# First stage of a gated block: products 5 to 7 ahead of the bias rows, bias additions ahead of the maxima

## Chip, cores and metric

One Trainium2 chip; the kernel runs on all 8 of its cores at once, each on its own part of the output. The metric is device time in microseconds of the slowest core. Lower is better.

## The reference

The model adds four gated blocks to `x`: a cross block, a quantised feed-forward, an attention block and a mixture of experts. What this text is about is the end of the first block and the start of the second:

```python
x = x + tanh(g_xattn[0]) * L0_xattn(layernorm(x), ctx, W, b)     # x W1 + mean(ctx) W2 + b
x = x + tanh(g_ffn[0])  * L0_ffn(layernorm(x), w_gate, w_up, w_down)

def L0_ffn(x, w_gate, w_up, w_down):
    x  = act_qdq(x)              # scale = max(|x|)/32767 over ALL of x; round, clip
    up = act_qdq(x @ lpbq_dequant(w_up).T)
    gate = act_qdq(x @ lpbq_dequant(w_gate).T)
    ...                          # sigmoid, two more act_qdq, then w_down

def lpbq_dequant(w):             # blocks of 32: s = max(|w|)/7; clip(round(w/s), -8, 7) * s
```

The scale of `act_qdq` needs the largest magnitude of the whole normalised `x`, all 8 batches of 256 rows, before one element can be quantised.

## The kernel before

Each core computes the first block for all 8 batches (16 tiles of 128 x 256), since the scale needs all of them. A batch `b` is two tiles. Its steps, by engine:

- TensorE: `a_turn(b)` transposes x, `a_product(b)` multiplies by the weight into banks 2 to 4 in turn. A matmul over the context's sums (`csum`, L1344) gives the bias rows; after VectorE has split them into a high and a low part, 16 small matmuls with selection rows (L1354, "the selection") spread them over 128 partitions, for even batches into banks 6 and 7, for odd ones into banks 0 and 1. `warm(n, bank)` issues matmuls whose result nobody reads. Products 5 and 6 stand between the sums' matmul and the selection, product 7 behind the selection.
- VectorE: `a_product_in(b)` (L580) forms `xc` from the product and x. The bias chain (L602 to L610) prepares the bias rows. `a_largest(b)` adds the bias of an even batch out of PSUM (L619) and takes the largest magnitude of each row (L623), one after the other; for odd batches it only takes the largest. `weight_clip(0, wg)` (L532) clips the gate weight, `gate_weight_value(h)` (L639) multiplies a third of it by its scales. At L659 it multiplies the rows' largest values by the reciprocal roots and keeps the greatest.
- ScalarE: `bias_out(i)` (L1059) copies the odd batches' bias rows into SBUF, four copies; `squares(b)` (L1070) sums squares of `xc`; `weight_round` adds the magic number 12582912 to the gate weight so that it rounds, and `weight_integer(0, wg)` (L1037) takes it off again after the clip.
- GpSimd: `add_bias(i)` (L416) adds the bias of the four odd batches; `rstd_of` (L422, L380) forms reciprocal roots from the sums of squares for batches 0 to 3, 4 and 5, and 6 and 7.

Order is that of the lines of each engine, with semaphore waits between engines. Behind the largest value (`largest(1, ...)`, a matmul that spreads it over the partitions, and L652), VectorE scales and rounds x (`x_quant`, L671), TensorE transposes it (`f_turn`, L1280), ScalarE takes the magic number off into the high part `xqh` (`x_high`, L1090), and VectorE forms the low part `xql` (`x_low`, L675: "the subtraction"). The gate weight is transposed in three halves (`weight_turn`, banks `WG_BANK`), split likewise (L1083, L537) and multiplied: `g_product(j, m)` issues 6 matmuls per 512 columns (L1274, L1433). From then on the products fill TensorE until about 91 us.

Of the kernel before, what the change touches and what calls it, by code (L numbers as in the profile page):

```python
# [19 lines left out]
ALU = mybir.AluOpType  # L20
# [3 lines left out]
P = 128  # L24
# [32 lines left out]
def gated_block_kernel(nc, a, out):  # L57
    with ExitStack() as ctx:
# [188 lines left out]
        def bank2(n):  # L247
            return ps[:, n, :].rearrange("p (a c) -> p a c", a=2)

        def tiles(b):  # L250
            return slice(TB * b, TB * b + TB)
# [3 lines left out]

        WG_BANK = (6, 3, 4)
        N_PARAMS = 18
# [104 lines left out]
        def _(pool):  # L362
# [34 lines left out]
            def weight_value(n, w, dst):  # L397

                wv = w.rearrange("p g (c k) -> p (g c) k", k=BLK)
                pool.wait_ge(w_sub, n + 1)  # L400
                nc.gpsimd.tensor_tensor(dst.rearrange("p g (c k) -> p (g c) k", k=BLK), wv, wabs[:, n].unsqueeze(2).to_broadcast([P, WBLK, BLK]), ALU.mult)\
                    .then_inc(w_deq, 1)
# [8 lines left out]
            def add_bias(i):  # L411

                b = 2 * i + 1
                pool.wait_ge(a_rbB, i + 1)
                pool.wait_ge(a_c0, b + 1)
                nc.gpsimd.tensor_tensor(xc[:, tiles(b), :], xc[:, tiles(b), :],  # L416
                                        rbB[:, i, :].unsqueeze(1).to_broadcast([P, TB, D]), ALU.add).then_inc(a_odd, 1)

            def rstd_of(b0_, b1_, k):
                q = slice(TB * b0_, TB * b1_)  # L420
                pool.wait_ge(a_ss, TB * b1_)
                nc.gpsimd.tensor_scalar(ve[:, q], ss[:, q], 1.0 / D, EPS, ALU.mult, ALU.add).then_inc(a_ve2, 1)  # L422
                pow_half(rs[:, q], ve[:, q], a_ve2, k, a_rstd2)
# [3 lines left out]
            add_bias(2)  # L427
            add_bias(3)
            rstd_of(0, 4, 1)
            rstd_of(4, 6, 2)  # L430
            rstd_of(6, 8, 3)
            for n in (1, 2):
# [77 lines left out]
        def _(dve):  # L510
# [86 lines left out]
            weight_scale(0, wg)  # L597
            a_product_in(4)

            dve.wait_ge(ld_b0, 16)  # L600
# [9 lines left out]
            nc.vector.scalar_tensor_tensor(rbl[:], rbs, rbm[:, 1:2], rbh[:].bitcast(F32), ALU.subtract, ALU.subtract).then_inc(a_rb, 1)  # L610
            a_product_in(5)

            def a_largest(b):
                if b % 2 == 0:
                    i = b // 2
                    dve.wait_ge(a_sel, 2 * (i // 2) + 1)
                    dve.wait_ge(a_c0, b + 1)
                    bias = bank2(6 + i // 2)[:, i % 2, :].unsqueeze(1).to_broadcast([P, TB, D])
                    nc.vector.tensor_tensor(xc[:, tiles(b), :], xc[:, tiles(b), :], bias, ALU.add).then_inc(a_even, 1)  # L619
                    dve.wait_ge(a_even, i + 1)  # L620
                else:
                    dve.wait_ge(a_odd, b // 2 + 1)
                ins = nc.vector.tensor_reduce(amc[:, tiles(b)], xc[:, tiles(b), :], AX.X, ALU.max, apply_absolute_value=True)  # L623
                if b == NB - 1:
                    then(ins)

            a_largest(0)
            weight_clip(0, wg)
            a_largest(2)
            a_product_in(6)  # L630
            a_largest(1)
            a_product_in(7)

            def gate_weight_value(h):

                third = slice(WBLK // 3 * h, WBLK // 3 * (h + 1))
                wv = wg.rearrange("p g (c k) -> p (g c) k", k=BLK)[:, third]
                dve.wait_ge(w_sub, 1)
                nc.vector.tensor_tensor(wv, wv, wabs[:, 0, third].unsqueeze(2).to_broadcast([P, WBLK // 3, BLK]), ALU.mult)\  # L639
                    .then_inc(w_deq0, 1)  # L640

            gate_weight_value(0)
            a_largest(4)
            a_largest(3)
            a_largest(6)
            a_largest(5)
            a_largest(7)

# [362 lines left out]
        def _(act):  # L1011
# [44 lines left out]
            def bias_out(i):  # L1056

                act.wait_ge(a_sel, 2 * (i // 2) + 2)
                nc.scalar.copy(rbB[:, i, :], bank2(i // 2)[:, i % 2, :]).then_inc(a_rbB, 1)  # L1059
# [4 lines left out]
            def squares(b):  # L1064
                if b % 2:
                    act.wait_ge(a_odd, b // 2 + 1)
                else:
                    act.wait_ge(a_even, b // 2 + 1)
                for t in range(TB * b, TB * b + TB):
                    nc.scalar.activation(squared[:, t, :], xc[:, t, :], ACT.Square, accum_out=ss[:, t:t + 1]).then_inc(a_ss, 1)  # L1070

            bias_out(2)
            bias_out(3)
            squares(0)

            nc.scalar.copy(x[:, 0:TB, :], xc[:, 0:TB, :])
            weight_integer(0, wg)
            for b in (2, 1, 3, 4, 5, 6, 7):
                squares(b)
# [188 lines left out]
        def _(pe):  # L1268
# [65 lines left out]

            for done in (14, 16):
                pe.wait_ge(a_xm, done)
                warm(2, 6)
            for done in (10, 12, 14):
                pe.wait_ge(a_csum, done)
                warm(2, 6)  # L1340
# [4 lines left out]
            ins.then_inc(a_rbmm, 1)  # L1345
            a_product(5)
            a_product(6)
            pe.wait_ge(a_rb, 1)
            pe.wait_ge(tanh_sel_ready, 2)
            for i in range(2):  # L1350
                for bank_, odd in ((6 + i, 0), (i, 1)):
# [4 lines left out]
                    ins.then_inc(a_sel, 1)  # L1356
            a_product(7)
            mm(ps[:, 5, 508:510], ones[0:1, :], rbm[0:1, 1:3], start=True, stop=True, skip_group_check=True).then_inc(a_smm, 1)
# [17 lines left out]

            pe.wait_ge(a_c0, NB)
            for done in (2, 4, 6):
                pe.wait_ge(a_ss, done)
                warm(2, 5)  # L1380
# [11 lines left out]

            pe.wait_ge(a_rbB, NB // 2)
            pe.wait_ge(a_even, NB // 2)
            for done in (10, 12, 14):
# [15 lines left out]
            def g_product(j, m):  # L1411
                n = KF * j + m
                pe.wait_ge(f_lo, 2 * j + 2)
                if n < KF:
                    pe.wait_ge(w_lo, min(n + 1, 3))
                if n == 3:
                    pe.wait_ge(a_shift, 1)
                if n >= 6:
                    pe.wait_ge(g_ev, n - 5)
                for k in range(KD):  # L1420
                    ins = split_product(bank(2 + n % 6), [w_[:, 1, k, m * P:(m + 1) * P] for w_ in (wTh, wTl)],
                                        [x_[:, k, CH * j:CH * j + CH] for x_ in (xqh, xql)], k == 0, k == KD - 1)
                ins.then_inc(g_mm, 1)
# [6 lines left out]
            for n, (w_, x_, waited, value) in enumerate(((wTh, xqh, f_hi, 2), (wTl, xqh, w_lo, 1), (wTh, xql, f_lo, 2))):  # L1430
                pe.wait_ge(waited, value)
                for k in range(KD):
                    ins = mm(bank(2), w_[:, 1, k, 0:P], x_[:, k, 0:CH], start=(n == 0 and k == 0), stop=(n == 2 and k == KD - 1),  # L1433
                             skip_group_check=True)
            ins.then_inc(g_mm, 1)
            f_turn(2)
            f_turn(3)
            g_product(0, 1)
            for m in range(2, KF):
# [334 lines left out]
```

## Time and profile before

| | us |
|---|---|
| median of 3 runs (238.18 to 241.21) | 238.97 |
| the profiled execution | 238.78 |
| its span, core 7, the slowest | 237.0 |
| spans of the other cores | 233.8 to 236.0 |
| TensorE busy | 211.5 (89%) |
| VectorE busy | 182.6 (77%) |
| ScalarE busy | 146.1 (62%) |
| GpSimd busy | 122.6 (52%) |

Busy shares are means over the whole span; the first stage is the stretch from 0 to about 50 us, the quantisation and first products the stretch to about 64 us. In the page's 40 slices TensorE's granted clock is at full rate all but in slices 7 and 8 (about 36 to 47 us) and again around 140 to 150 us.

### The profile page before, as it was taken

Reading aid. Unit: us, or ns where it says so; the run is one execution under the profiler, and the core shown is the slowest. Engines: PE = TensorE matmul, PEld = TensorE weight load, DVE = VectorE, ACT = ScalarE, POOL = GpSimd, SP = SyncE. Lnnn points to the kernel's source line nnn. Section 1 sums busy time; section 2 is a strip of 40 time slices with the busy share of each in tenths; the row PEclk is TensorE's granted clock in tenths of the full one; section 3 lists DMA queues with packets and bytes.
Section 4 is the critical chain, followed back from the end, with each engine's and each line's share of the span. In section 5 each row is a group of like instructions: output and inputs, shape, how many; then the busy total and the mean of one; then the engine's idle time right before and its main releaser. Section 6 shows DMA issues by size and latency. Waiting matters only on the chain.

```text
span 237.0 us, 3501 instructions; the slowest of 8 cores (233.8 to 237.0 us)
## 1 busy us (share of the span) xinstructions
PE 211.5 (89%) x1224; PEld 182.0 (77%) x1224; DVE 182.6 (77%) x390; ACT 146.1 (62%) x265; POOL 122.6 (52%) x131
## 2 busy tenths in 40 slices
PE   3889897989999999999998439999999899999994
PEld 3778675967788887888887339767888697899993
DVE  0388859979997856799999689685688968875665
ACT  2037829736789645999999499693245540076460
POOL 5156827810446400999994299463299000464341
PEclk9999996599999999999999756999999999999999
DMA  5996684000000002000003999000000500000001
GB/s 128 293 244 257 192 193 105 4 0 0 0 3 0 1 0 89 3 0 0 0 3 120 295 297 348 3 3 0 1 3 0 153 2 3 0 0 3 0 1 47
DMA packets 7185, 16.55 MB, mean 70 GB/s; under 512 B 2264, under 2 KB 4864, under 8 KB 6656
## 3 DMA queue, kind: packets, MB, share of 16 engines
q1 hardware_dynamic: 6320, 15.86, 22.4%
q10 hardware_dynamic: 848, 0.47, 0.8%
q8 instruction: 10, 0.16, 0.3%
q14 instruction: 7, 0.06, 0.1%
HBM read 15.28 MB, written 1.05 MB: 69 GB/s over the span
## 4 chain that ended last, share of the span: by engine, by line
PE 39%; DVE 27%; ACT 12%; DMA 7%; POOL 6%; issue 6%; SPq 1%; DVEq 0%; ACTq 0%; POOLq 0%
PE ps L1274 18%; DMA x<-in_x 7%; DVE gbuf L756 5%; PE ps L1287 4%; ACT ps L1180 4%; DVE amx L739 2%; POOL rs L380 2%; DVE ubuf L791 2%; DVE sigbuf L750 2%; PE ps L1690 2%; PE ps L1695 2%; ACT gbuf L1158 2%; PE ps L1691 2%; ACT sigbuf L1154 2%; DVE sigbuf L671 2%
## 5 line engine op out<-in xcount | busy, mean ns | idle before, releaser
L1287 PE MATMUL ps<-ones,ident 128*128 128x128 f32 x284 | 43.8, 316 | 14.0 <-DVE amx L791 6.4
L1287 PEld LDWEIGHTS ps<-ones,ident 128*128 128x128 f32 x284 | 41.3, 229 | 15.8 <-DVE amx L791 6.9
L1274 PE MATMUL ps<-xqh,wTh 128*128 128x512 f32 x94 | 37.5, 399 | 0.3 <-DVE wTl L537 0.3
L1274 PE MATMUL ps<-xql,wTh 128*128 128x512 f32 x94 | 36.7, 390 | 0.0
L1274 PE MATMUL ps<-xqh,wTl 128*128 128x512 f32 x94 | 36.6, 390 | 0.0
L447 POOL TENSOR_SCALAR gbuf<-gbuf,sg 128x512 f32<-128x512 f32 x20 | 23.4, 1192 | 15.0 <-DVE gbuf L761 15.0
L681 DVE TENSOR_REDUCE amx<-gbuf 128x1 f32<-128x512 f32 x24 | 15.7, 681 | 6.9 <-ACT gbuf L1097 6.9
L1274 PEld LDWEIGHTS ps<-xqh,wTh 128*128 128x128 f32 x94 | 17.7, 188 | 3.9 <-issue 0.5
L1274 PEld LDWEIGHTS ps<-xql,wTh 128*128 128x128 f32 x94 | 17.6, 188 | 3.7
L1274 PEld LDWEIGHTS ps<-xqh,wTl 128*128 128x128 f32 x94 | 17.7, 188 | 3.4
L1006 DVE SCALAR_TENSOR_TENSOR ubuf<-ps,ubuf 128x256 f32<-128x256 f32 x32 | 13.7, 479 | 7.7 <-PE ps L1274 7.6
L380 POOL TENSOR_TENSOR gbuf<-gbuf,neghalf 128x1 f32<-128x1 f32 (+1 forms) x7 | 5.1, 737 | 26.7 <-DVE gbuf L978 20.7
L1097 ACT COPY gbuf<-ps 128x512 f32<-128x512 f32 x24 | 13.7, 585 | 7.1 <-PE ps L1274 7.1
L506 POOL TENSOR_TENSOR hidl<-ubuf,hidh 128x256 fp32r<-128x256 f32 x16 | 10.3, 647 | 13.1 <-ACT ubuf L1262 13.0
L1310 PE MATMUL ps<-gbuf,ubuf 128*128 128x256 f32 x64 | 16.1, 406 | 0.4 <-DVE gbuf L568 0.4
L454 POOL TENSOR_SCALAR ubuf<-ubuf,cup 128x1536 f32<-128x1536 f32 (+2 forms) x9 | 12.4, 1404 | 7.7 <-DVE cup L784 7.7
L791 DVE CUSTOM_DVE_ANT_0 ubuf<-ps,ubuf 128x1536 f32<-128x1536 int16 (+2 forms) x9 | 14.0, 1579 | 1.7 <-ACT ps L1180 1.6
L739 DVE TENSOR_REDUCE amx<-ubuf 128x1 f32<-128x1024 f32 x12 | 14.5, 1206 | 0.6 <-ACT ubuf L1145 0.6
L756 DVE CUSTOM_DVE_ANT_0 gbuf<-gbuf,sigbuf 128x2048 f32<-128x2048 f32 x6 | 14.4, 2408 | 0.5 <-ACT gbuf L1158 0.5
L1180 ACT ACTIVATE ps<-gbuf,magic,cup 128x1536 f32<-128x1536 f32 (+2 forms) x9 | 13.2, 1487 | 2.4 <-DVE cup L784 1.7
L1310 PEld LDWEIGHTS ps<-gbuf,ubuf 128*128 128x128 f32 x64 | 12.3, 199 | 2.8 <-DVE gbuf L568 0.6
L394 POOL TENSOR_TENSOR ubuf<-ubuf,winv 128x1536 f32<-128x1536 f32 x2 | 5.6, 2784 | 15.9 <-DVE winv L528 15.9
(320 smaller groups left out, 547.2 us busy)
## 6 DMA issues: line engine op xcount, KB each, us to landing
xwbuf<-in_L_ffn_ff_w SPq DMA_DIRECT2D x2, 2048.0 KB, 19.5
x<-in_x SPq DMA_DIRECT2D x4, 512.0 KB, 12.7
ubuf<-in_ctxT SPq DMA_DIRECT2D x2, 1024.0 KB, 16.6
xwbuf<-in_L_ffn_q_w SPq DMA_DIRECT2D x1, 1024.0 KB, 6.6
xwbuf<-in_L_ffn_o_w SPq DMA_DIRECT2D x1, 1024.0 KB, 10.2
gbuf<-in_L_ffn_w_gate SPq DMA_DIRECT2D x1, 768.0 KB, 18.6
ubuf<-in_L_ffn_w_up SPq DMA_DIRECT2D x1, 768.0 KB, 4.7
ubuf<-in_L_ffn_w_down SPq DMA_DIRECT2D x1, 768.0 KB, 7.6
```

Of the source, the lines that this page charges most:

```text
L447: nc.gpsimd.tensor_scalar(piece, piece, sg[:, 1:2], MAGIC, ALU.mult, ALU.add).then_inc(g_rnd, 1)
L454: nc.gpsimd.tensor_scalar(ubuf[:, first:last], ubuf[:, first:last], cup[:, 0:1], MAGIC, ALU.mult, ALU.add)\
L681: nc.vector.tensor_reduce(amx[:, n:n + 1], g[:, m, CH * j:CH * j + CH], AX.X, ALU.max, apply_absolute_value=True)\
L739: nc.vector.tensor_reduce(amx[:, 24 + n:25 + n], u[:, 2 * h:2 * h + 2, CH * j:CH * j + CH], AX.XY, ALU.max)\
L756: nc.vector.tensor_tensor_reduce(g[:, m, :], g[:, m, :], low16(sig[:, m % 2, :], U16), 1.0, 0.0, ALU.mult, ALU.max, amx[:, 40 + m:41 + m]) ...
L791: nc.vector.tensor_tensor_reduce(ubuf[:, first:last], low_half(product_rounded(n), I16), low_half(ubuf[:, first:last], I16), 1.0, 0.0, ALU ...
L1006: ins = nc.vector.scalar_tensor_tensor(acc[:, t, :], expert_out(e, t), nG[:, t, e:e + 1], acc[:, t, :], ALU.mult, ALU.add)
L1097: nc.scalar.copy(g[:, m, CH * j:CH * j + CH], bank(2 + n % 6)).then_inc(g_ev, 1)
L1180: nc.scalar.activation(product_rounded(n), gbuf[:, first:last], ACT.Identity, scale=cup[:, 1:2], bias=magic[:])\
L1274: ins = mm(out_, w[w_], v[v_], start=start and n == 0, stop=stop and n == 2, skip_group_check=True)
L1287: mm(ps[:, bank_, 0:P], ident[:], ones[:], start=True, stop=True, skip_group_check=True)
L1310: ins = mm(bank2(2 + b % 3)[:, t, :], xT[:, k, c0:c0 + P], w0s[:, k, :], start=(k == 0), stop=(k == KD - 1), skip_group_check=True)
```

## The change

On TensorE, product 5 moves directly behind product 4, and product 7 behind product 6, ahead of the selection. Warm-up matmuls that waited for the subtraction of the mean from x are dropped, those that wait for the context's sums reduced from three to two; later warm-up waits for the first three bias additions and for other counts of squares. On VectorE, `a_product_in(5)` moves ahead of the bias chain, 6 and 7 directly behind it; then all additions are made (batches 0, 2, 4, 6 and now 7, which GpSimd made before), then the clip, then all maxima with the first weight product among them. The weight product takes the magic number off itself (`scalar_tensor_tensor`, add and multiply), so ScalarE's pass over the gate weight is gone, as is its fourth bias copy. ScalarE takes the squares in the order 0, 2, 1, 4, 3, 6, 5, 7. GpSimd makes three additions, and its roots cover batches 0 to 3, 4 to 6, and 7. The gate weight's halves are transposed into banks 6, 4, 7 in place of 6, 3, 4; the first chunk's products wait for one half of the low weights per two products; product (0, 1) stands ahead of turns 2 and 3.

```diff
-        WG_BANK = (6, 3, 4)
+        WG_BANK = (6, 4, 7)
@@ GpSimd
-                pool.wait_ge(w_sub, n + 1)
+                pool.wait_ge(w_sub, n)
-            def rstd_of(b0_, b1_, k):
+            def rstd_of(b0_, b1_, k, squared_by):
-                pool.wait_ge(a_ss, TB * b1_)
+                pool.wait_ge(a_ss, TB * squared_by)
-            add_bias(3)
-            rstd_of(0, 4, 1)
-            rstd_of(4, 6, 2)
-            rstd_of(6, 8, 3)
+            rstd_of(0, 4, 1, 5)
+            rstd_of(4, 7, 2, 7)
+            rstd_of(7, 8, 3, 8)
@@ VectorE
             a_product_in(4)
+            a_product_in(5)
...
-            a_product_in(5)
+            a_product_in(6)
+            a_product_in(7)
+            def a_bias(b):
+                i, odd = b // 2, b % 2
+                dve.wait_ge(a_sel, 2 * (i // 2) + odd + 1)
+                if odd:
+                    dve.wait_ge(a_rbB, NB // 2 - 1)
+                dve.wait_ge(a_c0, b + 1)
+                bias = bank2((0 if odd else 6) + i // 2)[:, i % 2, :].unsqueeze(1).to_broadcast([P, TB, D])
+                nc.vector.tensor_tensor(xc[:, tiles(b), :], xc[:, tiles(b), :], bias, ALU.add).then_inc(a_even, 1)
...
-            a_largest(0)
+            for b in (0, 2, 4, 6, 7):
+                a_bias(b)
             weight_clip(0, wg)
-            a_largest(2)
-            a_product_in(6)
-            a_largest(1)
-            a_product_in(7)
...
-                dve.wait_ge(w_sub, 1)
-                nc.vector.tensor_tensor(wv, wv, wabs[:, 0, third].unsqueeze(2).to_broadcast([P, WBLK // 3, BLK]), ALU.mult)\
-                    .then_inc(w_deq0, 1)
+                dve.wait_ge(w_clip, 1)
+                nc.vector.scalar_tensor_tensor(wv, wv, -MAGIC, wabs[:, 0, third].unsqueeze(2).to_broadcast([P, WBLK // 3, BLK]),
+                                               ALU.add, ALU.mult).then_inc(w_deq0, 1)
+            a_largest(0)
+            a_largest(2)
+            a_largest(1)
             gate_weight_value(0)
-            a_largest(4)
-            a_largest(3)
-            a_largest(6)
-            a_largest(5)
-            a_largest(7)
+            for b in (4, 3, 6, 5, 7):
+                a_largest(b)
@@ ScalarE
-            bias_out(3)
             squares(0)
             nc.scalar.copy(x[:, 0:TB, :], xc[:, 0:TB, :])
-            weight_integer(0, wg)
-            for b in (2, 1, 3, 4, 5, 6, 7):
+            for b in (2, 1, 4, 3, 6, 5, 7):
                 squares(b)
@@ TensorE
-            for done in (14, 16):
-                pe.wait_ge(a_xm, done)
-                warm(2, 6)
-            for done in (10, 12, 14):
+            a_product(5)
+            for done in (12, 14):
                 pe.wait_ge(a_csum, done)
                 warm(2, 6)
...
-            a_product(5)
             a_product(6)
+            a_product(7)
             pe.wait_ge(a_rb, 1)
...
-            a_product(7)
...
-            pe.wait_ge(a_c0, NB)
-            for done in (2, 4, 6):
+            for done in (1, 2, 3):
+                pe.wait_ge(a_even, done)
+                warm(2, 5)
+            for done in (1, 3, 5, 7):
                 pe.wait_ge(a_ss, done)
                 warm(2, 5)
...
-                    pe.wait_ge(w_lo, min(n + 1, 3))
+                    pe.wait_ge(w_lo, n // 2 + 1)
...
+            g_product(0, 1)
             f_turn(2)
             f_turn(3)
-            g_product(0, 1)
```

## Rows read from the trace of the kernel before

**Rows 1.** Chain of waits, whole span: start us, us, what it stands on

```profile
27.70 2.05 PE ps L1287 x16
...
38.08 0.61 DVE sigbuf L619
...
50.65 0.67 PE ps L1280 x4
...
61.60 0.56 DVE xql L675
62.29 0.63 PE ps L1280 x4
...
64.74 12.28 PE ps L1274 x54
```

**Rows 2.** Timeline of TensorE, 24 to 56 us: start us, us, instruction

```profile
24.08 1.89 PE L1310 MATMUL ps<-gbuf,ubuf 128*128 128x256 f32 x8
...
30.65 3.72 PE L1310 MATMUL ps<-gbuf,ubuf 128*128 128x256 f32 x16
34.30 0.38 PE L1354 MATMUL ps<-rbh,selr 8*128 8x256 f32 x1
...
54.16 1.04 PE L1280 MATMUL ps<-ident,sigbuf 128*128 128x128 f32 x8
```

**Rows 3.** Timeline of VectorE, 24 to 70 us; idle before in brackets

```profile
30.83 0.41 DVE L602 SCALAR_TENSOR_TENSOR gbuf<-ps,gbuf 8x256 f32<-8x256 f32 x1 [1.96 <-PE ps L1344]
...
32.76 0.86 DVE L580 SCALAR_TENSOR_TENSOR sigbuf<-ps,rs,x 128x256 f32<-128x256 f32 x2
35.07 0.69 DVE L619 TENSOR_TENSOR sigbuf<-sigbuf,ps 128x512 f32<-128x512 f32 x1 [1.45 <-PE ps L1354]
...
36.40 1.69 DVE L532 TENSOR_SCALAR gbuf<-gbuf 128x1536 f32<-128x1536 f32 x1
...
46.49 0.68 DVE L639 TENSOR_TENSOR gbuf<-gbuf,wabs 128x512 f32<-128x512 f32 x1
48.35 0.17 DVE L659 CUSTOM_DVE_ANT_0 amn<-amc,rs 128x16 f32<-128x16 f32 x1 [1.18 <-POOL rs L380]
...
56.37 0.69 DVE L675 SCALAR_TENSOR_TENSOR xql<-ps,xqh 128x512 fp32r<-128x512 f32 x1
...
69.72 0.95 DVE L532 TENSOR_SCALAR ubuf<-ubuf 128x1536 f32<-128x1536 f32 x1
```

**Rows 4.** Timeline of ScalarE, 27 to 56 us, and its groups by form

```profile
27.55 1.03 ACT L1053 CAST selr<-sel 8x1024 fp32r<-8x1024 bf16 x1
...
36.50 0.65 ACT L1059 COPY gbuf<-ps 128x256 f32<-128x256 f32 x2 [0.31 <-PE ps L1354]
...
38.35 1.58 ACT L1037 ACTIVATE gbuf<-gbuf,nmagic 128x1536 f32<-128x1536 f32 x1
...
55.10 1.28 ACT L1090 ACTIVATE xqh<-ps,nmagic 128x512 fp32r<-128x512 f32 x2
...
L1070 ACT ACTIVATE gbuf<-sigbuf 128x256 f32<-128x256 f32 x16 | 6.5, 408 | 0.7 <-DVE sigbuf L619 0.7
```

**Rows 5.** GpSimd's lines (ns min/median/max) and groups by form (busy us, mean ns)

```profile
L422 POOL TENSOR_SCALAR ve<-ss x3: 198/203/453, 43.4 to 46.8; 128x4 f32<-128x4 f32 x2, 128x8 f32<-128x8 f32 x1
...
L416 POOL TENSOR_TENSOR sigbuf<-sigbuf,gbuf x4: 1266/1432/1985, 36.0 to 41.7; 128x512 f32<-128x512 f32 x4
...
L380 POOL TENSOR_TENSOR rs<-ve,neghalf 128x8 f32<-128x8 f32 x1 | 1.6, 1646 | 0.1
...
L380 POOL TENSOR_TENSOR gbuf<-gbuf,neghalf 128x2 f32<-128x2 f32 x1 | 0.7, 700 | 0.0
```

**Rows 6.** TensorE busy, granted clock, 41 to 47 us: core 3, core 7

```profile
41.00:47.00 6.00, 4.00 (x32) 1.00 0.02 4
...
41.00:47.00 6.00, 5.39 (x25) 0.50 0.00 1
```

**Rows 7.** Timeline of TensorE on core 2, 42 to 49 us

```profile
43.06 4.18 PE L1287 MATMUL ps<-ones,ident 128*128 128x128 f32 x18 [0.56 <-issue]
```

More of the change, by code:

```diff
@@ L610, in _ @@
             nc.vector.scalar_tensor_tensor(rbl[:], rbs, rbm[:, 1:2], rbh[:].bitcast(F32), ALU.subtract, ALU.subtract).then_inc(a_rb, 1)
-            a_product_in(5)
+            a_product_in(6)
[8 more added lines that the diff above has]
+                nc.vector.tensor_tensor(xc[:, tiles(b), :], xc[:, tiles(b), :], bias, ALU.add).then_inc(a_even, 1)
             def a_largest(b):
                 if b % 2 == 0:
[L615 to L620, printed above, removed]
+                    dve.wait_ge(a_even, b // 2 + 1)
+                elif b == NB - 1:
+                    dve.wait_ge(a_even, NB // 2 + 1)
                 else:
@@ L1064, in squares @@
             def squares(b):
-                if b % 2:
+                if b == NB - 1:
+                    act.wait_ge(a_even, NB // 2 + 1)
+                elif b % 2:
                     act.wait_ge(a_odd, b // 2 + 1)
@@ L1391, in largest @@
                 ins.then_inc(mx_all, 1)
-            pe.wait_ge(a_rbB, NB // 2)
-            pe.wait_ge(a_even, NB // 2)
+            pe.wait_ge(a_rbB, NB // 2 - 1)
+            pe.wait_ge(a_even, NB // 2 + 1)
             for done in (10, 12, 14):
```

## The prediction

> **What bounds the kernel now.** I read the chain of waits first [rows 1]. From the start of the quantised block's big products (64.74 us) TensorE runs without a gap for 27 us, so a microsecond won ahead of that point is carried on, and one won beside it is not. Ahead of it the chain passes warm-up matmuls, the bias rows, VectorE's additions and maxima and the clip of the gate weight, and then stands on GpSimd: VectorE waits 1.18 us for the last reciprocal root before it forms the largest normalised value at 48.35 [rows 3]. The reader should see three holes in VectorE's order there: 1.96 us before 30.83 (the sums' matmul), 1.45 us before 35.07 (the bias rows) and that 1.18 us [rows 3]. From 49.97 to 61.5 VectorE has next to no hole and ends the chain again: TensorE's turn at 62.29 follows the subtraction at 61.60 [rows 1]. The stage has two hurdles, then: the largest value, and VectorE's quantisation.
>
> The sum is made against the profiled execution, 238.78 us with a span of 237.0; it lies 0.19 under the median shown.
>
> **TensorE and the bias rows.** Product 4 ends at 24.08 + 1.89 = 25.97 [rows 2]. Product 5 now starts there: its transposed input and its bank have long been free. Two products took 3.72 [rows 2], so it ends at 27.83. Two waits on the context's sums are left, each with two warm matmuls; 16 records of such matmuls took 2.05 [rows 1], so 8 take 1.02: 28.85. ScalarE has moved on from the last sum by 27.55 [rows 4], so nothing holds the matmul over the sums. Before, it stood behind warm-up until 29.75: 0.9 gained. VectorE's bias chain starts at 30.83 - 0.9 = 29.95. Product-in 5, moved ahead of it, costs 0.86 [rows 3] and lies in the 1.96 us hole: nothing. If the hole were gone, it would cost that 0.86.
>
> The chain took 32.76 - 30.83 = 1.93 [rows 3], so it ends at 31.88. On TensorE products 6 and 7 follow the sums' matmul where 5 and 6 did from 30.65 [rows 2], 0.9 earlier, from 29.75, and the selection starts at 33.4 instead of 34.30 [rows 2]; product 7, before behind it, fills the time in which it would wait.
>
> **VectorE.** Product-in 6 from 31.88; product-in 7 waits for product 7, then runs 33.47 to 34.26. The first bias rows land 35.07 - 34.30 = 0.77 after the selection's start [rows 2, 3], at 34.2. Five additions follow, one of them new (batch 7): each 0.61 from start to start [rows 1], bounds 0.60 to 0.69 [rows 3]. They end at 37.31. Batch 7's waits for ScalarE's third copy, ready near 36, are hidden.
>
> The clip took 1.69 here and 0.95 later [rows 3], and GpSimd's additions between 1.27 and 1.99 [rows 5]: they held each other up. The slow price puts the next instruction at 38.9, the fast one at 38.3; I take 38.6. Three maxima, priced like the additions, bring 40.4. The weight's product with the magic number taken off in it is an unseen form; nearest is the plain product, 0.68 [rows 3], below it 0.60; above, twice 0.68. I take 0.68, as both read the same two operands. Five maxima and the second weight product end VectorE's part at about 44.8; bounds 44.3 to 45.9.
>
> **ScalarE.** The third copy can start 2.2 us after the selection's start, as at 36.50 before [rows 2, 4]: 35.6. From 36.50 to 38.35 lay two copies, the squares of batch 0 and the copy of x, 1.85; one copy (0.65 for two [rows 4]) is gone, so 1.53 remain: 37.15. Subtracting the magic number (1.58 [rows 4]) is gone. Sixteen squares took 6.5 [rows 4], 0.80 a batch from start to start, so five batches are done at 40.35, seven at 41.95, eight at 42.75. Batch 3 needs GpSimd's second addition, near 38.3, and batch 5 the third, near 39.8; both come before ScalarE does.
>
> **GpSimd.** With three additions instead of four it is free by 39.8. The first root covers 8 columns (0.20 + 1.65), the second 6 instead of 4, the third 2 instead of 4: 1.65 and 0.70 are rows [rows 5], six lie between at 1.33. With 0.20 for each preparation [rows 5] and an estimated 0.17 between instructions, and 0.1 to wake up: 40.45 + 2.02 = 42.47; + 1.70 = 44.17; + 1.07 = 45.24. One preparation was stretched to 0.45 beside a weight product of VectorE [rows 3, 5], which adds 0.25: 45.5. Low 45.2, high 46.3 (the worst lock, below). So GpSimd stays last, VectorE's wait shrinks to about 0.7, and the largest value moves from 48.35 to 45.5: **2.85 us gained**, bounds 2.05 to 3.15.
>
> The Trainium skill (SBUF — State Buffer, SBUF: two separate sides) says that GpSimd and a VectorE instruction of two SBUF inputs take the shared ports for a whole instruction, whoever comes first. The stretched preparation and additions agree. By that rule the second weight product would wait out the second root as well, and the sum would come to 237.25 in place of 236.45.
>
> I don't charge such a wait: the product at 46.49 started while GpSimd was busy with its second root, and still took 0.68 [rows 3].
>
> **Quantisation.** The first step to scale 1.62 us later is untouched. But product (0,1) is put ahead of turns 2 and 3. TensorE issued turn 2 at 54.16 [rows 2]; now 6 matmuls come first. 54 of them took 12.28 [rows 1], so these take 1.36. Turn 2 starts at 55.52, and ScalarE gets it 0.67 later [rows 1], at 56.19 instead of 55.10; two such steps of ScalarE took 1.28 [rows 4], so one 0.70 with its tail. VectorE's third subtraction starts at 56.89, against 56.37 [rows 3]. VectorE is full from there to the turn at 62.29, so **0.52 us is lost**. In return TensorE loses a 0.28 us hole, which buys nothing while VectorE is last. Bounds: nothing lost if VectorE finds slack, 0.8 if turn 3 delays it too. The new banks and the looser waits on weight halves cost nothing: the halves were there in that order before.
>
> **Sum:** 238.78 - 2.85 + 0.52 = 236.45, called 236.5.
>
> **Rivals.**
> - The reorder is hidden: VectorE's third subtraction doesn't slip. For it: TensorE gains its hole. Against it: ScalarE's input for it comes from the delayed turn. 238.78 - 2.85 = 235.9.
> - The lock at its worst: GpSimd waits for VectorE's weight products, as at 46.49, and these wait for a running root, as the clip may have waited for an addition (1.69 against 0.95 [rows 3]). The first product then holds the first preparation for 0.45; the second waits 0.5 for the second root and holds the third preparation for 0.7 in all: 45.24 + 0.45 + 0.7 = 46.4, less 0.1 of overlap. 238.78 - 2.05 + 0.52 = 237.25. For it: all three stretched rows [rows 3, 5]; against it: the 0.68 at 46.49. It is the rule of the Trainium skill's page SBUF — State Buffer named above.
> - The low clock: nine warm matmuls and the first weight turn now start at about 41.1, after the weight's first product, and have to be out of the way by 45.7. On core 7 the clock from 41 to 47 was 0.50, that is 1.2 GHz; of the eight cores three showed 1.00 there [rows 6]. On core 2 the 18 records took 4.18 [rows 7]; with the turn's four at that price, 41.1 + 0.93 + 4.18 = 46.2, 0.5 late, and the largest value's own few matmuls another 0.3 (estimate): 237.25. Against it: earlier warm-up is now denser.
> - The change doesn't reach the end: the time won is waited away further on, 238.5. Against it: the gapless 27 us.
> - Slower: the low clock outlasts the largest value and holds through the first products. Each set of 6 matmuls takes as long again, 1.36 more. The net gain of 2.33 is gone after 1.7 products; through three it is 238.78 - 2.33 + 4.08 = 240.5.
>
> **How the numbers follow.** Forecast 0.50, hidden reorder 0.14, worst lock 0.12, low clock 0.12, not carried 0.04, slower 0.04, a gain larger than all of these 0.04. The forecast's own bounds, with the sizes left open above, are 236.1 to 237.1. The range 235.3 to 238.0 takes in the next three and leaves out about one in ten, beside the spread between executions. Faster by over 2% (under 234.2) would need 4.8 us, twice what I find: 0.04. Slower by over 2% needs over 243.7: 0.02. Within 2%, about what a measurement of this kernel can tell from no change: 0.94.
>
> **What would show it.** Right: the selection starts 0.9 earlier, relative to product 4's end; the five additions without a gap; the last square some 3.5 us earlier; the largest value 2.85 earlier, with GpSimd named as what VectorE waited for; in the quantisation a hole of half a microsecond ahead of the third subtraction, ended by ScalarE. Wrong: a hole on VectorE ahead of the additions; a weight product over 1 us; warm matmuls still running when the largest value is formed; TensorE waiting there at 1.2 GHz; or no hole in the quantisation.

## The result, and the profile after

The changed kernel takes 236.72 us (median of 4 executions, 236.35 to 237.05) beside 238.85 us for the kernel before (median of 4, 238.18 to 241.21): a ratio of 0.9917, 95% interval 0.9891 to 0.9943, about 2.1 us saved. The forecast was 236.5, range 235.3 to 238.0, and "within 2%". In some executions the cores of one die or of both run at a lower granted clock and take some 5% longer; such executions are left out of all times, and such cores out of all readings.

The profiled execution took 237.05 us, with a span of 235.1 on core 5, the slowest. The first view is the chain of waits of that core (start us, us, what it stands on), to be held beside [rows 1].

```profile
30.82 3.65 PE ps L1315 x16
34.47 2.12 PE ps L1357 x16
38.29 3.22 ACT gbuf L1077 x16
41.96 1.65 POOL rs L380
```

The additions and the clip have left the chain, and ScalarE's squares and GpSimd's roots have taken their place. Second, VectorE's timeline on the same core (idle before in brackets), as in [rows 3]:

```profile
30.93 0.41 DVE L602 SCALAR_TENSOR_TENSOR gbuf<-ps,gbuf 8x256 f32<-8x256 f32 x1 [1.05 <-PE ps L1347]
...
34.51 0.88 DVE L579 SCALAR_TENSOR_TENSOR sigbuf<-ps,rs,x 128x256 f32<-128x256 f32 x2 [0.79 <-PE ps L1315]
35.30 3.07 DVE L622 TENSOR_TENSOR sigbuf<-sigbuf,ps 128x512 f32<-128x512 f32 x5
38.28 1.15 DVE L531 TENSOR_SCALAR gbuf<-gbuf 128x1536 f32<-128x1536 f32 x1
39.36 1.86 DVE L631 TENSOR_REDUCE amc<-sigbuf 128x2 f32<-128x512 f32 x3
41.14 0.68 DVE L644 SCALAR_TENSOR_TENSOR gbuf<-gbuf,wabs 128x512 f32<-128x512 f32 x1
41.74 3.04 DVE L631 TENSOR_REDUCE amc<-sigbuf 128x2 f32<-128x512 f32 x5
44.70 0.68 DVE L644 SCALAR_TENSOR_TENSOR gbuf<-gbuf,wabs 128x512 f32<-128x512 f32 x1
46.40 0.17 DVE L664 CUSTOM_DVE_ANT_0 amn<-amc,rs 128x16 f32<-128x16 f32 x1 [1.02 <-POOL rs L380]
...
54.94 0.69 DVE L680 SCALAR_TENSOR_TENSOR xql<-ps,xqh 128x512 fp32r<-128x512 f32 x1 [0.43 <-ACT xqh L1095]
...
60.09 0.63 DVE L680 SCALAR_TENSOR_TENSOR xql<-ps,xqh 128x512 fp32r<-128x512 f32 x1
```

From the additions at 35.30 to the second weight product no hole is left; then VectorE still waits 1.02 us for GpSimd's last root. New is the hole of 0.43 us ahead of the third subtraction. Third, TensorE's timeline, beside [rows 2], and fourth, GpSimd's timeline, beside [rows 5], both on core 5:

```profile
19.24 1.09 PE L1285 MATMUL ps<-ident,x 128*128 128x128 f32 x8 [1.45 <-DMA x<-in_x]
...
20.98 3.32 PE L1315 MATMUL ps<-gbuf,ubuf 128*128 128x256 f32 x8
...
25.35 3.62 PE L1315 MATMUL ps<-gbuf,ubuf 128*128 128x256 f32 x16
28.80 1.05 PE L1292 MATMUL ps<-ones,ident 128*128 128x128 f32 x8
29.79 1.03 PE L1347 MATMUL ps<-ubuf,csum 128*8 128x256 f32 x4
...
34.40 0.38 PE L1357 MATMUL ps<-rbh,selr 8*128 8x256 f32 x1
...
42.36 2.54 PE L1292 MATMUL ps<-ones,ident 128*128 128x128 f32 x18
```

```profile
41.60 0.28 POOL L422 TENSOR_SCALAR ve<-ss 128x8 f32<-128x8 f32 x1 [1.03 <-ACT gbuf L1077]
41.96 1.65 POOL L380 TENSOR_TENSOR rs<-ve,neghalf 128x8 f32<-128x8 f32 x1
43.70 0.21 POOL L422 TENSOR_SCALAR ve<-ss 128x6 f32<-128x6 f32 x1
43.99 1.32 POOL L380 TENSOR_TENSOR rs<-ve,neghalf 128x6 f32<-128x6 f32 x1
...
45.67 0.69 POOL L380 TENSOR_TENSOR rs<-ve,neghalf 128x2 f32<-128x2 f32 x1
```

Cores receive x at different moments, and so the stages are compared by differences of start times on one core. "Turn 4" is the transposition of batch 4 (L1280 before, L1285 after: 19.65 on core 7 before, 19.24 on core 5 after), "bias chain" its first instruction (L602), "largest" the instruction at L659 (L664 after), "fifth subtraction" the one before the last products' gapless stretch (61.51 before, 60.09 after).

| us between starts | before | after |
|---|---|---|
| turn 4 to selection | 13.91 to 13.94 on five cores, 14.41, 14.64, 14.65 on the others | 13.41 to 13.48 on seven cores, 15.16 on core 5 |
| bias chain to largest | 17.51 to 17.52 | 15.45 to 15.47 |
| largest to first scaling | 1.62 to 1.63 (1.93 on core 2) | 1.62 |
| first scaling to third subtraction | 6.39 to 6.41 | 6.90 to 6.95, 7.74 on core 4 |
| first scaling to fifth subtraction | 11.53 to 11.55 | 12.05 to 12.10, 12.88 on core 4 |
| fifth subtraction to end of span, slowest core | 175.5 | 175.0 |

So 2.06 us are won between the bias chain and the largest value, 0.5 to 1.2 ahead of the selection, and 0.52 are given back in the quantisation. Core 5 is the slowest after because its product 3 took 3.32 us, where core 6 took 1.97, at a granted clock of about half (last section); core 6 is next, at 235.0, because it got its x late (turn 4 at 20.86, on the six others between 17.35 and 19.49).

### The profile page after: what moved, and what is told of

Its sections match the earlier page's. It is cut to its first block, busy times and chain, and to the rows that moved or that the text cites. A ratio compares the mean times of both kernels' runs of the same rounds, so it can differ in the third digit from the quotient of the medians.

```text
span 235.0 us, 3506 instructions; the slowest of 8 cores (231.4 to 235.1 us)
## 1 busy us (share of the span) xinstructions
PE 208.1 (89%) x1228; PEld 179.7 (76%) x1228; DVE 182.7 (78%) x391; ACT 144.3 (61%) x263; POOL 120.8 (51%) x130
## 4 chain that ended last, share of the span: by engine, by line
PE 44%; DVE 21%; ACT 14%; DMA 7%; POOL 5%; issue 5%; SPq 1%; DVEq 0%; ACTq 0%; POOLq 0%
PE ps L1279 19%; DMA x<-in_x 7%; DVE gbuf L761 5%; PE ps L1315 4%; ACT ps L1185 4%; PE ps L1292 3%; DVE amx L744 2%; DVE ubuf L796 2%; DVE sigbuf L755 2%; PE ps L1285 2%; PE ps L1694 2%; ACT gbuf L1077 2%; PE ps L1699 2%; ACT gbuf L1163 2%; PE ps L1695 2%
## 5 line engine op out<-in xcount | busy, mean ns | idle before, releaser
L1292 PE MATMUL ps<-ones,ident 128*128 128x128 f32 x288 | 43.2, 310 | 11.6 <-DVE amx L796 6.6
L1292 PEld LDWEIGHTS ps<-ones,ident 128*128 128x128 f32 x288 | 40.7, 222 | 13.1 <-DVE amx L796 7.2
L1315 PE MATMUL ps<-gbuf,ubuf 128*128 128x256 f32 x64 | 14.8, 384 | 0.4 <-DVE gbuf L567 0.4
L1315 PEld LDWEIGHTS ps<-gbuf,ubuf 128*128 128x128 f32 x64 | 11.8, 190 | 2.5 <-DVE gbuf L567 0.6
## 6 DMA issues: line engine op xcount, KB each, us to landing
x<-in_x SPq DMA_DIRECT2D x4, 512.0 KB, 14.1
```

What stands on the lines that cost most here:

```text
L1292: mm(ps[:, bank_, 0:P], ident[:], ones[:], start=True, stop=True, skip_group_check=True)
L1315: ins = mm(bank2(2 + b % 3)[:, t, :], xT[:, k, c0:c0 + P], w0s[:, k, :], start=(k == 0), stop=(k == KD - 1), skip_group_check=True)
```

## The experiments

**Order of turns and product (0, 1) put back.** The theory is that the 0.52 us lost in the quantisation come from that one swap; the rival, that other new waits cause them.

```diff
-            g_product(0, 1)
             f_turn(2)
             f_turn(3)
+            g_product(0, 1)
```

> The changed kernel with one thing undone: turns 2 and 3 stand ahead of product (0, 1) again; banks and looser waits stay. Theory (the reorder delays VectorE's third subtraction by 0.52): from the first scaling step to the fifth subtraction 11.54 us as in the kernel before, against 12.07 in the changed one, no hole ahead of the third subtraction, and a time 0.5 us under the changed kernel's, about 236.2. Rival (the reorder is hidden, or wins TensorE's 0.28 us hole): the interval moves, but the time stays, 236.7, or rises to 237.0.

Measured: 235.48 us (one execution; the kernel before on that chip: 237.94 to 239.22 in four). One execution can't price half a microsecond, so the stage decides. VectorE's timeline on core 7 of this kernel:

```profile
46.98 1.14 DVE L676 TENSOR_SCALAR sigbuf<-sigbuf,xa 128x256 f32<-128x256 f32 x4
...
53.38 0.68 DVE L680 SCALAR_TENSOR_TENSOR xql<-ps,xqh 128x512 fp32r<-128x512 f32 x1
...
58.52 0.63 DVE L680 SCALAR_TENSOR_TENSOR xql<-ps,xqh 128x512 fp32r<-128x512 f32 x1
```

The hole ahead of the third subtraction is gone: 53.38 - 46.98 = 6.40 from the first scaling, 11.54 to the fifth, both those of before, while bias chain to largest stays at 15.45. Cores 2 and 6 agree (11.54 and 11.56 to the fifth); on core 3 it is 12.36, where the granted clock was 0.50 from 46 to 48 us. The swap alone costs 0.52.

**Product 5 back behind the sums' matmul.** This parts the order of the products from the dropped warm-up: VectorE's product-in 5 goes back as well.

```diff
...
-            a_product(5)
             for done in (12, 14):
                 pe.wait_ge(a_csum, done)
                 warm(2, 6)
...
+            a_product(5)
             a_product(6)
```

> The changed kernel with product 5 moved back behind the sums' matmul (and its product-in behind the bias chain); product 7 stays ahead of the selection. Theory: TensorE's work ahead of the selection is the same either way, so product 5's place is worth only the time in which TensorE would wait for ScalarE's last sum, 0.6 to 0.8 us; from the start of turn 4 to the selection 14.1 us against 13.4 in the changed kernel, time 237.3. Rival (the place of product 5 is what the gain ahead of the bias chain comes from): 14.3 to 14.6, time 237.6 to 237.9. Second rival (the dropped warm-up waits alone did it): 13.4, time unchanged.

This run has no time that can be compared; its stages are read on cores 0 to 4. TensorE's timeline on core 2:

```profile
27.31 0.71 PE L1292 MATMUL ps<-ones,ident 128*128 128x128 f32 x4 [0.51 <-ACT ubuf L1033]
28.11 1.03 PE L1346 MATMUL ps<-ubuf,csum 128*8 128x256 f32 x4
29.07 5.45 PE L1315 MATMUL ps<-gbuf,ubuf 128*128 128x256 f32 x24
34.45 0.38 PE L1357 MATMUL ps<-rbh,selr 8*128 8x256 f32 x1
```

Product 5 out of the way brings the sums' matmul only 0.74 us forward on this core (28.11, turn 4 at 20.04: 8.07, against 8.81): TensorE now has to wait for ScalarE's context sums, 0.51 us in one place. All three products then stand ahead of the selection (5.45 us), which comes 14.41 after turn 4, 0.99 later than in the changed kernel (14.11 to 14.65 on cores 0 to 4) and no earlier than before the change. The largest value follows suit: 26.40 after turn 4, against 25.42. Four of the five cores lie in the band of the first rival (14.3 to 14.6) or up to 0.05 above it, and only core 4 at the 14.1 of the theory, so the gain ahead of the selection comes from the place of product 5; the second rival's 13.4 is refuted. Ahead of the sums product 5 fills time in which TensorE would partly wait; behind them it delays the selection by most of its length.

**The magic number taken off by ScalarE again.** The weight product is the plain one, ScalarE's pass stands after the squares of batches 0, 2 and 1.

```diff
-                pool.wait_ge(w_sub, n)
+                pool.wait_ge(w_sub, n + 1)
...
-                dve.wait_ge(w_clip, 1)
-                nc.vector.scalar_tensor_tensor(wv, wv, -MAGIC, wabs[:, 0, third].unsqueeze(2).to_broadcast([P, WBLK // 3, BLK]),
-                                               ALU.add, ALU.mult).then_inc(w_deq0, 1)
+                dve.wait_ge(w_sub, 1)
+                nc.vector.tensor_tensor(wv, wv, wabs[:, 0, third].unsqueeze(2).to_broadcast([P, WBLK // 3, BLK]), ALU.mult)\
+                    .then_inc(w_deq0, 1)
...
-            for b in (2, 1, 4, 3, 6, 5, 7):
+            for b in (2, 1):
+                squares(b)
+            weight_integer(0, wg)
+            for b in (4, 3, 6, 5, 7):
                 squares(b)
```

> The changed kernel with the magic number taken off by ScalarE again, behind the squares of batch 1, and a plain product on VectorE. Theory (the roots on GpSimd, which follow ScalarE's squares, end the stage; VectorE only waits): everything behind moves by the pass's 1.48 us: from the start of the bias chain to the largest value 16.9 us against 15.46, time 238.2. Rival (VectorE ends the stage, the roots are hidden): 15.5 and no change. Rival between: only what goes beyond VectorE's wait, 15.9.

Measured: 238.92 us (median of 5 executions, 237.93 to 239.67), 1.0005 times the kernel before, interval 0.9950 to 1.0059. Timelines of GpSimd and VectorE on core 1:

```profile
41.69 1.65 POOL L380 TENSOR_TENSOR rs<-ve,neghalf 128x8 f32<-128x8 f32 x1
43.43 0.65 POOL L422 TENSOR_SCALAR ve<-ss 128x6 f32<-128x6 f32 x1
```

```profile
39.75 0.69 DVE L644 TENSOR_TENSOR gbuf<-gbuf,wabs 128x512 f32<-128x512 f32 x1 [0.19 <-ACT gbuf L1042]
...
43.33 0.68 DVE L644 TENSOR_TENSOR gbuf<-gbuf,wabs 128x512 f32<-128x512 f32 x1
46.57 0.17 DVE L664 CUSTOM_DVE_ANT_0 amn<-amc,rs 128x16 f32<-128x16 f32 x1 [2.56 <-POOL rs L380]
```

Bias chain to largest is 17.29 in place of 15.46 (on all cores but core 6), a loss of 1.83. VectorE waits only 0.19 for ScalarE and its own part ends 0.28 later; the rest is the wait for GpSimd, 2.56 in place of 1.02. ScalarE's pass, 1.57 us, pushes back the squares, these the roots (the first starts 12.41 after the bias chain, 11.03 in the changed kernel, so 1.38 later), and one preparation beside the weight product was stretched from 0.21 to 0.65; the two make up the 1.83. The theory's 16.9 had the pass and not the stretch. The plain product took 0.69 and 0.68, the form with two operations 0.68: the second operation cost VectorE nothing here, and the pass that it replaces stood in front of the roots.

**Batch 7 added by GpSimd again.** Four additions on GpSimd, a fourth bias copy on ScalarE, four additions on VectorE.

```diff
+            add_bias(3)
...
-            for b in (0, 2, 4, 6, 7):
+            for b in (0, 2, 4, 6):
                 a_bias(b)
...
+            bias_out(3)
...
```

> The changed kernel with the bias of batch 7 added by GpSimd again, as a fourth addition, and ScalarE's fourth copy. Theory: the fourth addition ends near 42.1 on the clock of the changed kernel's profile, so the first root starts 0.5 us later than at 41.6; from the start of the bias chain to the largest value 15.8 to 16.0 us against 15.46, time 237.2. Rival (the addition's whole price moves): 16.8, time 238. Rival (GpSimd had room): 15.46, and VectorE has 0.61 less to do, time unchanged.

Measured: 236.50 us (one execution on the same chip); bias chain to largest 15.98 to 16.00 on all cores but one, 0.53 later. Timelines of GpSimd and VectorE on core 1:

```profile
33.75 5.69 POOL L416 TENSOR_TENSOR sigbuf<-sigbuf,gbuf 128x512 f32<-128x512 f32 x4 [4.18 <-ACT gbuf L1063]
```

```profile
38.79 1.20 DVE L643 SCALAR_TENSOR_TENSOR gbuf<-gbuf,wabs 128x512 f32<-128x512 f32 x1
```

The four additions occupied GpSimd for 5.69 us where three took 4.47, and the weight product that started inside the fourth took 1.20 instead of 0.68. The part of the change that shifts work from GpSimd is worth 0.53, as the theory had it.

**Maxima taken batch by batch again.** In the loop each addition is followed by its maximum, and the clip comes after five of each; only the two remaining maxima and the weight products follow. If ScalarE gets its batches too late in this order, the largest value comes later; if GpSimd's additions and VectorE's own end decide, it does not.

```diff
...
             for b in (0, 2, 4, 6, 7):
                 a_bias(b)
+                a_largest(b)
             weight_clip(0, wg)
-            a_largest(0)
-            a_largest(2)
             a_largest(1)
             gate_weight_value(0)
-            for b in (4, 3, 6, 5, 7):
+            for b in (3, 5):
                 a_largest(b)
```

> The changed kernel with each maximum right behind its batch's addition again; batches 1, 3 and 5 take theirs behind the clip. Theory (GpSimd's roots end the stage): VectorE loses 0.1 us at each of five pairs, which its 1.02 us wait for GpSimd covers; the wait shrinks to about 0.5, and from the bias chain to the largest value stays 15.46. Rival (additions first are worth their 0.5 us): 15.9 to 16.0. Rival (squares wait for later additions): more than 16.

Measured: 237.00 us (one execution), bias chain to largest 16.18 to 16.19 on six cores, 0.72 late, which is in the band of the last rival (more than 16). Timelines of VectorE and of GpSimd on core 7:

```profile
40.12 0.95 DVE L531 TENSOR_SCALAR gbuf<-gbuf 128x1536 f32<-128x1536 f32 x1
```

```profile
34.35 3.74 POOL L416 TENSOR_TENSOR sigbuf<-sigbuf,gbuf 128x512 f32<-128x512 f32 x3 [3.51 <-ACT gbuf L1063]
...
40.12 2.45 POOL L380 TENSOR_TENSOR rs<-ve,neghalf 128x8 f32<-128x8 f32 x1
```

The clip and the first root start in the same moment, 40.12, and the root takes 2.45 instead of 1.65. That is 0.80 lost; the root starts 0.09 sooner after the bias chain than in the changed kernel (40.12 - 29.18 = 10.94, there 41.96 - 30.93 = 11.03), and 0.71 remain, the whole loss. So ScalarE's squares were not late, and none of the three explanations held: what decides is where the clip falls. On core 1 the root began 0.04 ahead of the clip and took its 1.65; there turn 4 to largest is 25.86, against 26.13 to 26.20 on cores 2 to 7. That is still 0.45 more than in the changed kernel (25.41), as the weight products fell into the two later preparations, which took 0.54 and 0.28 instead of 0.21 and 0.19. With the additions first, the clip falls beside GpSimd's additions, which then take 4.47 instead of 3.74; but GpSimd still waits 1.03 for the squares afterwards (41.60, first profile of GpSimd above), and that covers it.

**Roots for four, two and two batches.** In the changed kernel GpSimd waits for five batches' squares before its first root; here for four, with squares in the order 0, 2, 1, 3, 4, 5, 6, 7.

```diff
-            rstd_of(0, 4, 1, 5)
-            rstd_of(4, 7, 2, 7)
-            rstd_of(7, 8, 3, 8)
+            rstd_of(0, 4, 1, 4)
+            rstd_of(4, 6, 2, 6)
+            rstd_of(6, 8, 3, 8)
...
```

> The changed kernel with the first root already behind four batches of squares, in the order 0, 2, 1, 3, 4 to 7, and the roots cut as before: batches 0 to 3, 4 and 5, 6 and 7. Theory (GpSimd's chain, started by the eighth square, is what VectorE waits for): it starts 0.8 us earlier and has narrower second and wider third root; from the bias chain to the largest value 14.5 to 14.7 us against 15.46, the wait on VectorE under 0.2. Rival (the root's price is its number of instructions, the start doesn't matter): 15.3 to 15.5.

Measured: 235.49 us (one execution). Timelines of GpSimd and VectorE on core 1:

```profile
39.13 1.65 POOL L380 TENSOR_TENSOR rs<-ve,neghalf 128x8 f32<-128x8 f32 x1
...
42.52 1.01 POOL L380 TENSOR_TENSOR rs<-ve,neghalf 128x4 f32<-128x4 f32 x1
```

```profile
42.77 0.67 DVE L644 SCALAR_TENSOR_TENSOR gbuf<-gbuf,wabs 128x512 f32<-128x512 f32 x1
43.56 0.17 DVE L664 CUSTOM_DVE_ANT_0 amn<-amc,rs 128x16 f32<-128x16 f32 x1
```

VectorE's wait is down to 0.1; bias chain to largest is 14.57 to 14.59 on all eight cores, 0.88 less, as the theory had it. The last root is wider than the changed kernel's (1.01 against 0.69), yet all are over sooner, as the first starts 0.88 sooner after the bias chain (39.13 - 28.98 = 10.15 against 11.03). Grouping and order of squares are those of the kernel before, so this part of the change cost 0.88, which the other parts outweigh.

**No warm-up behind product 5.** The eight matmuls that fill TensorE from product 5 to the sums' matmul go.

```diff
-            for done in (12, 14):
-                pe.wait_ge(a_csum, done)
-                warm(2, 6)
```

> The changed kernel without the two warm-up pairs that stand between product 5 and the sums' matmul. Theory (TensorE's own work sets the start of the bias chain; ScalarE's last sum is 0.85 us earlier): from the start of turn 4 to the sums' matmul 7.95 us against 8.81, to the selection 12.6 against 13.4, everything behind 0.85 earlier. Rival (the clock falls without that work, to 1.2 GHz in the products behind it): the selection no earlier than 13.4, products 6 and 7 taking up to twice 3.65.

Measured: 235.86 us (one execution). On six cores the sums' matmul comes 7.92 to 8.33 after turn 4 (8.81 after the change), on core 3 8.40, on core 0, where it waited 1.17 for ScalarE, 9.16. Turn 4 to largest is 24.54 on core 4 (43.79 - 19.25), in the changed kernel 25.42 (44.25 - 18.83 on its core 4): 0.88 won. It is 24.5 to 25.0 on all cores but core 0, where it is 26.65. The fall of the clock that the rival expected did not come: products 6 and 7 took 3.72 on every core, what two products took before [rows 2]. VectorE's timeline on core 4:

```profile
26.99 1.56 DVE L579 SCALAR_TENSOR_TENSOR sigbuf<-ps,rs,x 128x256 f32<-128x256 f32 x4
28.47 0.40 DVE L602 SCALAR_TENSOR_TENSOR gbuf<-ps,gbuf 8x256 f32<-8x256 f32 x1
...
29.42 0.82 DVE L606 TENSOR_SCALAR rbm<-rbm 8x2 f32<-8x2 f32 x1
```

The bias chain now follows product-in 5 without a hole, so VectorE is the limit there, and its third step takes 0.82 where it took 0.16 in the changed kernel (31.89 on core 5): it falls beside GpSimd's multiplication of the gate weight (27.16 to 30.22 on this core). The hole of 0.79 that stood ahead of product-in 7 takes that up.

**All three together.** The turns first, the early roots, and no warm-up behind product 5: the three edits above that won something.

> The changed kernel with the three edits of the other runs together: turns 2 and 3 ahead of product (0, 1), no warm-up ahead of the sums' matmul, and roots for batches 0 to 3, 4 and 5, 6 and 7 with squares in the order 0, 2, 1, 3 to 7. Theory (three separate holes on one path, which add up): 0.85 + 0.9 + 0.52 = 2.25 us under the changed kernel, about 234.5; from the start of turn 4 to the sums 7.95 us, from the bias chain to the largest value 14.5 to 14.6, from the first scaling step to the fifth subtraction 11.54. Rival (a later hurdle takes part of it, such as the clock without the warm-up): 235.5 to 236.

Measured: 234.80 us (median of 6, 233.52 to 236.62) against 238.73 for the kernel before on that chip (11 executions, 237.76 to 239.97): 0.9849, interval 0.9799 to 0.9899: faster than the kernel before, though whether by 2% stays open. With the changed kernel it was not compared side by side; its median is 1.9 us lower. On core 3 turn 4 to largest is 23.64 (25.41 in the changed kernel, 1.77 won) and first scaling to fifth subtraction 11.55 (0.5 won), together 2.27. Turn 4 to largest is 25.12 and 25.13 on cores 1 and 7, 0.3 won, and 25.88 on core 4, nothing won, where VectorE had waited 1.35 for the gate weight's transfer. Timelines of GpSimd and VectorE on core 1.

```profile
38.13 2.37 POOL L380 TENSOR_TENSOR rs<-ve,neghalf 128x8 f32<-128x8 f32 x1
...
41.97 0.66 POOL L422 TENSOR_SCALAR ve<-ss 128x4 f32<-128x4 f32 x1
```

```profile
38.32 0.67 DVE L644 SCALAR_TENSOR_TENSOR gbuf<-gbuf,wabs 128x512 f32<-128x512 f32 x1
...
43.74 0.17 DVE L664 CUSTOM_DVE_ANT_0 amn<-amc,rs 128x16 f32<-128x16 f32 x1 [1.19 <-POOL rs L380]
```

Here a weight product falls into the first root, which takes 2.37, and the next one into a preparation (0.66), and a wait for GpSimd is back, 1.19 on all three cores. On these three the granted clock was also 0.76 from 43 to 50 us, where it was 1.00 on the five others, and first scaling to fifth subtraction 12.25 to 12.36 instead of 11.54. There a later hurdle took part of the gain, as the rival had it, and the median lies 0.3 above the theory's 234.5. These three cores have the longest spans (232.7, 232.0 and 232.3 us, against 230.0 to 231.1), and so they set the time of that execution.

## Why the prediction came out as it did

**TensorE and the bias rows: mechanism right, size off.** The step "0.9 gained" was forecast as one number. The stretch from turn 4 to the selection became 1.2 shorter where core 7's stretch of before is the measure (14.65 to 13.42 or 13.48) and 0.5 shorter for the five cores at 13.91 to 13.94. Two terms were mis-sized. Two products back to back took 25.35 to 28.80, 3.45, not the 3.75 that I charged in all for the pair. And the start that I subtracted from was core 7's, where TensorE stood 0.83 us in a wait for GpSimd's subtraction of the mean, which I did not compare with other cores. TensorE's timelines of the kernel before, on core 7 and then on core 0:

```profile
26.80 0.71 PE L1287 MATMUL ps<-ones,ident 128*128 128x128 f32 x4 [0.83 <-POOL x L388]
```

```profile
24.61 0.71 PE L1287 MATMUL ps<-ones,ident 128*128 128x128 f32 x4 [0.16 <-POOL x L388]
```

That wait is 0.82 on core 2, 0.64 on core 4 and 0.15 to 0.18 on the five others, close to the differences between their stretches to the selection. The change drops the wait, so that TensorE's own work sets this stretch, and the cores are equal: 13.41 to 13.48, but for core 5.

**VectorE: the order right, its end too late.** The five additions ran without a gap, 0.60 us from start to start (38.28 - 35.30 = 2.98 for five; 0.61 forecast). The clip held VectorE for 1.08 from start to start where I had charged 1.3, and the weight product for 0.60 with its tail beside the next instruction where I had charged 0.68. VectorE's part ended 45.38 - 34.40 = 10.98 after the selection's start, not 11.4. The clip took 1.15, between the 0.95 and 1.69 of [rows 3].

**GpSimd last, as forecast, which hid VectorE's earlier end.** Its last root ended 11.96 after the selection (46.36 - 34.40); forecast 12.1. Two errors cancelled in part: the first preparation began 7.20 after the selection, forecast 7.05, and the 0.25 charged for a stretched preparation came to 0.08 (0.28 against 0.20). So the wait of VectorE was 1.02 rather than 0.7, and the largest value came at 12.00 after the selection (14.05 before), where 12.1 was forecast: 2.05 won, 1.95 expected. The last square is 42.75 - 33.4 = 9.35 after the selection in the forecast, 43.42 + 0.40 - 34.40 = 9.42 in the profile. The chain of waits names the squares and the roots.

**Quantisation: right.** 0.52 forecast, 0.51 to 0.56 found on seven cores, and the run with the turns first takes it away.

**The sum.** From turn 4 to the fifth subtraction I forecast 2.33 less. After the change six cores need 39.08 to 39.18; before it, five cores needed 41.12 to 41.15 and core 7 needed 41.86: 2.0 and 2.7 less. The median fell by 2.13, between these. That it lands so near the forecast is in part luck: the slowest core after the change is core 5, which needed 40.85 with its slow product 3, a loss that no term of the sum holds, and the reference of before was a core with a wait that most others did not have. TensorE's gapless stretch lasts 25.9 us before (64.74 to 90.65), not 27, which changes nothing in the sum.

**The rivals.** The hidden reorder is refuted by the turns-first run. The gain was carried to the end (175.0 us behind the fifth subtraction, 175.5 before). The worst lock didn't come about: on core 5 the second weight product started at 44.70, in the middle of a root that lasted from 43.99 to 45.31, and took 0.68. The Trainium skill (SBUF — State Buffer, SBUF: two separate sides) says that whoever starts first holds the shared ports for its whole instruction. The traces agree with the rule where VectorE was first (the preparation of 0.65 us that began 0.10 into a weight product and ended 0.07 behind it, run with the magic number on ScalarE) and where an addition of GpSimd was first (the product of 1.20 us, run with batch 7 on GpSimd). They don't agree with it for the roots: not here, nor on core 1 of the last experiment, where the root was first and was the one that took longer. In the stretch of the low-clock rival the clock fell on core 4 alone (0.61 in 44 to 48 us), where it cost 0.8 us (fifth subtraction 12.88 after the first scaling instead of 12.05); that is not the slowest core.

**Where the gain is.** By the runs that undo single parts, each undone by itself and measured from the bias chain to the largest value: ScalarE's pass 1.83, batch 7 on VectorE 0.53, the clip ahead of the maxima 0.72. Their sum, 3.08, is more than the 2.06 won. Against it stands the 0.88 that the new grouping of roots and order of squares cost, a price that the forecast did not ask for; with it the sum is 2.20. The prices need not add, as each part undone brings a collision of its own with it (a stretched preparation, a stretched root). The largest share is the one that the forecast put on ScalarE's path: a pass in front of the squares, which delays the roots.

## What to carry to other kernels

A wait read on one core is not the wait of all: before a term of a sum is taken from it, compare the same row on the other cores. An instruction on an engine that has idle time is still paid for if another engine's last step waits behind it: of ScalarE's pass of 1.57 us, 1.38 reached the roots. Waiting for one more batch, to do more in one instruction, delayed the whole chain behind it by 0.88. After a reorder, look which instructions of VectorE and GpSimd now meet: the clip on top of a root cost 0.8, the same clip beside additions nothing, because GpSimd had a wait of 1.03 behind them.

## What was not expected of the hardware

**Where VectorE met a root, it was GpSimd that lost.** A root of 8 columns took 1.65 us by itself, 2.45 where VectorE's clip (0.95) started at the same moment, and 2.37 where a weight product (0.67) started 0.19 behind it: longer by 0.80 and 0.72, while the VectorE instruction took its usual time. But where the root started 0.04 to 0.13 ahead of the clip (core 1, maxima by batch) or of a weight product (all eight cores with early roots, five with all three together), it took 1.65 and the product 0.67 to 0.70. So the outcome goes with the distance of the starts, and not simply with who was first; why, these runs do not show. Beside GpSimd's additions VectorE lost as well: the clip took 1.69 in [rows 3] against 0.95, and a weight product 1.20 against 0.68.

**The clock can fall in a busy stretch.** On core 5 after the change TensorE had waited 1.45 us for x, then worked from 19.24 almost without a hole, and still product 3 ran at a granted clock of 0.57, most of it at 1.2 GHz. Its view by stretches of time (us, TensorE busy with its matmuls, granted clock, DMA share, GB/s):

```profile
19.00:21.00 2.00, 1.76 (x17) 1.00 0.56 232
21.00:24.30 3.30, 3.30 (x11) 0.57 0.31 124
```

Core 6, whose wait for x at the same place was 0.77 us, had 1.00 throughout and took 1.97 for the same product. The wait alone does not explain it: in the run with the magic number on ScalarE, core 5 waited 1.51 us at this place, kept 1.00 and took 1.97 as well. What made the difference stays open.

**Warm-up can cost what it was to save.** In the run with maxima by batch, on core 6 the 18 warm matmuls ran at 1.2 GHz (granted clock 0.50 from 43 to 46.8 us) and reached up to the largest value's own matmul at 46.64. TensorE's timeline there:

```profile
42.80 4.05 PE L1291 MATMUL ps<-ones,ident 128*128 128x128 f32 x18
```

The first scaling came 3.23 us after the largest instead of 1.62 (3.07 on core 1, 2.37 on core 2), twice the price that the forecast's rival of the low clock had put on it. In the changed kernel the same 18 took 2.54 on core 5 and stood in nobody's way.
